# A graph network's dense adjacency: bf16 one-hots in batches of 16, weights in three parts

**Profile.** One profiled execution on the slowest core, in us unless ns is written; L12 is line 12 of the kernel. 1 busy time (PEld: TensorE's weight loads), 2 busy tenths in 40 slices (PEclk: granted clock), 3 DMA queues, 4 the chain that ended last, 5 costly groups with the idle time before them and its releaser, 6 DMA issues. The chain is left out here.

```text
span 5296.0 us, 104176 instructions
## 1 busy us (share of the span) xinstructions
PE 4163.3 (79%) x32481; PEld 3983.2 (75%) x32481; DVE 3159.7 (60%) x14923; ACT 1958.1 (37%) x5254; POOL 1902.4 (36%) x1741
## 2 busy tenths in 40 slices
PE   5999999999979999899975666666666666666666
PEld 5999999999969999899963666666666666666664
DVE  7999999999940000200034666666666666666666
ACT  3333333333330001100022555555555555555554
POOL 2001333001200000000003776767767676767760
PEclk9999999999989999999986888888888888888887
DMA  4322323223257775577723322222222222222221
GB/s 147 129 107 120 127 101 127 114 114 126 100 196 282 281 289 233 224 278 289 281 108 81 74 72 68 70 69 71 72 68 71 68 71 68 70 70 71 71 65 54
DMA packets 185326, 674.61 MB, mean 127 GB/s; under 512 B 49600, under 2 KB 133429, under 8 KB 166226
## 3 DMA queue, kind: packets, MB, share of 16 engines
q1 hardware_dynamic: 124978, 549.73, 27.1%
q0 software_dynamic: 55984, 120.52, 9.8%
q10 hardware_dynamic: 4080, 0.54, 0.1%
HBM read 503.56 MB, written 167.08 MB: 127 GB/s over the span
## 5 line engine op out<-in xcount | busy, mean ns | idle before, releaser
L599 POOL DMA_INDIRECT arena<-att_rows,idx_all x1612 | 1611.0, 999 | 767.6 <-issue 457.8
L645 PE MATMUL bank<-arena 128*128 128x128 f32 (+1 forms) x14406 | 1754.2, 277 | 4.7 <-PEq L570 4.7
L645 PEld LDWEIGHTS bank<-arena 128*128 128x128 f32 x14406 | 1680.7, 193 | 5.1 <-issue 5.1
L1663 PE MATMUL bank<-work,arena 128*128 128x128 f32 x3224 | 570.1, 332 | 825.2 <-DVE mid L1486 781.7
L1663 PEld LDWEIGHTS bank<-work,arena 128*128 128x128 f32 x3224 | 491.1, 233 | 851.1 <-ACT work L1573 427.2
L774 DVE TENSOR_SCALAR work<-iota_blk,scratch 128x98 f32<-128x98 f32 x3125 | 994.5, 318 | 0.0
L844 PE MATMUL bank<-work 128*128 128x98 f32 x6250 | 850.1, 282 | 83.5 <-DVE work L774 74.5
L844 PEld LDWEIGHTS bank<-work 128*128 128x128 f32 x6250 | 784.5, 197 | 110.8 <-DVE work L774 99.0
L773 DVE TENSOR_SCALAR work<-iota_blk,scratch 128x128 f32<-128x128 f32 x3125 | 849.6, 272 | 6.8 <-PE bank L844 5.5
L907 ACT COPY arena<-bank 128x392 f32<-128x392 f32 x782 | 379.4, 485 | 941.2 <-PE bank L844 941.2
L628 DVE BATCH_NORM_STATS2 stats<-mid 128x6 f32<-128x128 f32 (+1 forms) x147 | 42.5, 289 | 1110.0 <-ACT mid L686 1110.0
(11 more groups left out here) (210 smaller groups left out, 4942.7 us busy)
## 6 DMA issues: line engine op xcount, KB each, us to landing
arena<-adjacency SPq DMA_DIRECT2D x98, 3136.0 KB, 10.4
adjacency<-arena SPq DMA_DIRECT2D x49, 3136.0 KB, 9.8
scratch<-in_edge_attr SPq DMA_DIRECT2D x402, 128.0 KB, 2.1
arena<-att_rows,idx_all POOLq DMA_INDIRECT x1612
att_rows<-work SPq DMA_DIRECT2D x25, 128.9 KB
work<-in_x SPq DMA_DIRECT2D x25, 125.0 KB
x_rows<-work SPq DMA_DIRECT2D x25, 125.0 KB
work<-x_rows SPq DMA_DIRECT2D x25, 125.0 KB
```

Source lines behind the costliest of these rows:

```text
L599: pool.indirect_dma_start(out=out_rows[:, j, 0:width], out_offset=None, in_=table, in_offset=bass.IndirectOffsetOnAxis(ap=chunk_idx[:, j:j ...
L645: ins = nc.tensor.matmul(agg_bank[b % 2][:, 0:n], h_nodes[:, i, :], source[:, i, 0:n], start=(i == 0), stop=False)
L1663: ins = nc.tensor.matmul(bank[4 + d][:, 0:P], rows[:, u, j, 0:P], prob_turned[:, d, j * P:(j + 1) * P], start=(j == 0), stop=(j == J - 1))
```

**Old kernel.**

- time, median of 3 runs: 5310.08 us (5309.78 to 5315.28)
- profiled execution, its own time: 5297.77 us
- span of the profile: 5296.0 us
- PE busy (TensorE): 4163.3 us, 79%
- DVE busy (VectorE): 3159.7 us, 60%
- ACT busy (ScalarE): 1958.1 us, 37%
- POOL busy (GpSimd): 1902.4 us, 36%
- mean granted TensorE clock: 0.905 of full

**Computes.**

```python
for i in range(L):                       # L = 3
    agg = jax.ops.segment_sum(h[src] * w[:, None], dst, num_segments=N)
    x = h + agg
    x = jax.nn.relu(_bn(x @ W0s[i], bn1_g[i], bn1_b[i]))
    x = x @ W1s[i]
    x = jax.nn.relu(_bn(x, bn2_g[i], bn2_b[i]))
    h = _bn(x, bn3_g[i], bn3_b[i])
    ...
```

**Change tried.** The one-hots are bf16 and are made for 16 pairs at a time, each by one tensor_tensor of VectorE in place of 16 tensor_scalar: the pair's number within the batch is the innermost axis, so that TensorE reads the columns of one pair 16 elements (32 bytes) apart. The f32 weight is split into three bf16 numbers whose sum is the weight, and the high one-hot is multiplied by each. TensorE adds three bf16 matmuls in PSUM in place of one f32 product. A batch is four groups, and two batches are buffered. Columns used by the general path alone are made there now, and scratch buffers of the attention move.

```diff
-RING = 5
+BATCH = 16
+PER_BATCH = BATCH // GROUP
...
+        def split_weights(dve, s, k):
+            cols, n = staged_cols[:, s % 2], SPLITS * s
+            if k == 0:
+                dve.wait_ge(staged, s + 1)
+                ins = nc.vector.tensor_tensor(rest, exact, cols[:, 2:4, :], ALU.subtract)
+            elif k == 1:
+                dve.wait_ge(split, n + 1)
+                ins = nc.vector.tensor_copy(cols[:, 4:6, :], rest)
...
+                pool.iota(low_iota[:, :, :], pattern=[[1, P], [0, BATCH]], base=0, channel_multiplier=0,
+                          allow_small_or_imprecise_dtypes=True)
+                pool.iota(high_iota[:, :, :], pattern=[[P, HI], [0, BATCH]], base=0, channel_multiplier=0,
+                          allow_small_or_imprecise_dtypes=True)
...
+                def build_batch(dve, q):
+                    s, c = divmod(q, P // BATCH)
+                    cols = staged_cols[:, s % 2, :, c * BATCH:(c + 1) * BATCH]
+                    if c == 0:
+                        dve.wait_ge(split, SPLITS * (s + 1))
+                    if q >= 2:
+                        dve.wait_ge(group_done, PER_BATCH * (q - 1))
+                    high = high_hot[:, q % 2]
+                    nc.vector.tensor_tensor(high, high_iota[:, :, :], bcast(cols[:, 1, :], 1, HI),
+                                            ALU.is_equal).then_inc(high_ready, 1)
+                    nc.vector.tensor_tensor(low_hot[:, q % 2], low_iota[:, :, :], bcast(cols[:, 0, :], 1, P), ALU.is_equal)
+                    dve.wait_ge(high_ready, q + 1)
+                    for k in range(3):
+                        part = cols[:, 2 + 2 * k:4 + 2 * k, :]
+                        ins = nc.vector.tensor_tensor(
+                            pair_hot[:, q % 2, k].rearrange("p (h d) w -> p h d w", d=PAIR), bcast(high, 2, PAIR),
+                            bcast(part, 1, HI), ALU.mult)
+                    ins.then_inc(batch_ready, 1)
...
-                                for g in range(NGROUP):
...
-                                    for j in range(min(GROUP, NPAIR - g * GROUP)):
-                                        c = k * GROUP + j
-                                        low, mark = onehots(g, j)
-                                        nc.vector.tensor_scalar(low, iota_lo, cols[:, 0, c:c + 1], None, ALU.is_equal)
-                                        ins = nc.vector.tensor_scalar(mark, iota_mark, cols[:, 1, c:c + 1],
-                                                                      cols[:, 2, c:c + 1], ALU.is_equal, ALU.mult)
-                                    ins.then_inc(pair_ready, 1)
+                                for q in range(NBATCH):
+                                    s, c = divmod(q, P // BATCH)
+                                    build_batch(dve, q)
...
                                             for j in range(min(GROUP, NPAIR - g * GROUP)):
-                                                low, mark = onehots(g, j)
-                                                ins = nc.tensor.matmul(whole[:, :, j * PAIR:(j + 1) * PAIR], low,
-                                                                       mark.rearrange("p (h d) -> p h d", d=PAIR),
-                                                                       start=True, stop=True)
+                                                w = turn * GROUP + j
+                                                for k3 in range(3):
+                                                    ins = nc.tensor.matmul(
+                                                        whole[:, :, j * PAIR:(j + 1) * PAIR], low_hot[:, q % 2, :, w],
+                                                        pair_hot[:, q % 2, k3, :, w].rearrange("p (h d) -> p h d", d=PAIR),
+                                                        start=(k3 == 0), stop=(k3 == 2))
                                             ins.then_inc(group_done, 1)
```

More of the change, by code:

```diff
@@ L69, in gnn_program @@
     NWIDE = -(-N // WIDE)
+    NBATCH = -(-NPAIR // BATCH)
     assert N % (BLK * BS) == 0 and FE * 2 == P and CH > SLOTS and NSUPER >= 3 and LAST > P
@@ L92, in gnn_program @@
         idx_all = sb("idx_all", [P, CH, J], I32)
-        dst_col = sb("dst_col", [P, CH, J], I16)
         dst_rel = sb("dst_rel", [P, CH, J])
-        w_col = sb("w_col", [P, CH, J])
         mid = sb("mid", [P, NP])
@@ L99, in gnn_program @@
         arena = sb("arena", [P, ARENA])
-        scratch = sb("scratch", [P, 4096])
+        scratch = sb("scratch", [P, 2 * CHUNK + 18 * P + 12 * P])
         idx = sb("idx", [P, 1, J], I32)
@@ L103, in gnn_program @@
         wide_int = sb("wide_int", [1, 1], I32)
-        work = sb("work", [P, 5400])
+        low_iota = sb("low_iota", [P, P, BATCH], BF16)
+        high_iota = sb("high_iota", [P, HI, BATCH], BF16)
+        HOT = (P + HI + 3 * HI * PAIR) * BATCH // 2
+        work = sb("work", [P, max(5400, 2 * HOT + CHUNK + 3 * P // 2)])
         w0 = sb("w0", [P, LAYERS, P])
@@ L200, in gnn_program @@
         pair_ints = cut(2 * CHUNK, 2, KINDS * P, dt=I32, of=scratch).rearrange("p s (k n) -> p s k n", n=P)
[L201 to L206, removed]
+        SRC, DST, WGT, LOW_I, REL, LOW, HIGH, FIRST, SECOND = range(KINDS)
+        staged_at = 2 * CHUNK + 2 * KINDS * P
+        staged_cols = cut(staged_at, 2, 4 * P, of=scratch).rearrange("p s n -> p (s n)").bitcast(BF16).rearrange(
+            "p (s k n) -> p s k n", s=2, n=P)
+        exact, rest = (cut(staged_at + 8 * P + k * 2 * P, 2, P, of=scratch) for k in range(2))
+        hot = cut(0, 2, HOT).rearrange("p s n -> p (s n)").bitcast(BF16).rearrange("p (s n) -> p s n", s=2)
+        low_hot = hot[:, :, 0:P * BATCH].rearrange("p s (n w) -> p s n w", w=BATCH)
+        high_hot = hot[:, :, P * BATCH:(P + HI) * BATCH].rearrange("p s (n w) -> p s n w", w=BATCH)
+        pair_hot = hot[:, :, (P + HI) * BATCH:].rearrange("p s (k n w) -> p s k n w", k=3, w=BATCH)
+        junk = cut(2 * HOT, CHUNK).bitcast(BF16).rearrange("p (k n) -> p k n", k=2)
+        below_junk = cut(2 * HOT + CHUNK, 3 * P // 2).bitcast(BF16).rearrange("p (k n) -> p k n", k=3)
         runs_in = [sem(f"runs_in{k}") for k in range(2)]
@@ L211, in gnn_program @@
         starts_set, index_step, stage_turned = sem("starts_set"), sem("index_step"), sem("stage_turned")
-        staged, below_set, x_in = sem("staged"), sem("below_set"), sem("x_in")
-        STEPS = 7
+        staged, below_set, x_in, split = sem("staged"), sem("below_set"), sem("x_in"), sem("split")
+        STEPS, SPLITS = 6, 4
         dst_words = dst.rearrange("(e o) -> e o", o=1)
@@ L277, in index_pairs @@
                 after(dve, below_set, s - 1)
-                ins = nc.vector.tensor_scalar(ti[:, LO_I, :], ti[:, SRC, :], P - 1, None, ALU.bitwise_and)
+                ins = nc.vector.tensor_scalar(ti[:, LOW_I, :], ti[:, SRC, :], P - 1, None, ALU.bitwise_and)
             elif k == 1:
-                ins = nc.vector.tensor_scalar(ti[:, HI_I, :], ti[:, SRC, :], 7, 1, ALU.logical_shift_right,
-                                              ALU.logical_shift_left)
+                ins = nc.vector.tensor_scalar(t[:, REL, :], ti[:, DST, :], pair_node[:, s:s + 1], None, ALU.subtract)
             elif k == 2:
-                ins = nc.vector.tensor_scalar(t[:, REL, :], ti[:, DST, :], pair_node[:, s:s + 1], None, ALU.subtract)
+                dve.wait_ge(index_step, n + 1)
+                ins = nc.vector.tensor_copy(t[:, LOW, :], ti[:, LOW_I, :])
             elif k == 3:
                 dve.wait_ge(index_step, n + 1)
-                ins = nc.vector.tensor_copy(t[:, LO, :], ti[:, LO_I, :])
+                ins = nc.vector.tensor_tensor(t[:, HIGH, :], ti[:, SRC, :], ti[:, LOW_I, :], ALU.subtract)
             elif k == 4:
[L288 to L292, removed]
-            else:
-                dve.wait_ge(index_step, n + 6)
-                ins = nc.vector.tensor_tensor(t[:, FAR_COL, :], t[:, MARK, :], ti[:, HI_I, :], ALU.add)
+                dve.wait_ge(index_step, n + 2)
+                ins = nc.vector.scalar_tensor_tensor(t[:, FIRST, :], t[:, REL, :], 0.0, t[:, WGT, :], ALU.is_equal, ALU.mult)
+            else:
+                dve.wait_ge(index_step, n + 2)
+                ins = nc.vector.scalar_tensor_tensor(t[:, SECOND, :], t[:, REL, :], 1.0, t[:, WGT, :], ALU.is_equal, ALU.mult)
             ins.then_inc(index_step, 1)
@@ L301, in turn_pairs @@
             after(pe, staged, s)
-            for k, kind in enumerate((LO, FAR_COL, WGT)):
+            for k, kind in enumerate((LOW, HIGH, FIRST, SECOND)):
                 ins = nc.tensor.transpose(bank[3][:, k * P:(k + 1) * P], pair_rows[:, s % 2, kind, :], ident[:, :])
@@ L308, in stage_pairs @@
             act.wait_ge(stage_turned, s + 1)
+            after(act, split, SPLITS * s)
             if used is not None and s >= 2:
-                act.wait_ge(used, PER_SUPER * (s - 1))
```

(104 more changed lines are left out.)

**Predicted.** VectorE was taken to bound the loop before, TensorE after at 23 us a block. That removes 5.2 us x 49 blocks, about 255 us, giving 5060 us, range 4970 to 5520.

**After the run.** The kernel now needs 21.9% more time.

The kernel takes 6474.62 us (6452.95 to 6491.95, 4 runs) against 5309.93 us before (4 runs): 1.2194 times the time, 95% interval 1.2152 to 1.2236. It was forecast to become faster. The profiled execution spans 6450.9 us, 1154.9 us more than before, and nearly all of that lies in the loop that builds the matrix: the first of its matmuls starts at 70.3 us and the last at 2620.4 us, 2550 us, where it took 1412 us before (67.9 to 1479.9). What follows the loop took 3816 us before and takes 3831 us now.

A forecast was written before the change was run, and what follows sets the result against it.

The forecast's parts named there:

- the 0.058 us of the estimate: Loop's TensorE: each of 192 bf16 matmuls a block takes half an f32 instruction, 0.058 us, 11.1 us together.
- That VectorE sets the pace before and stops doing so: First layer's loop: VectorE paces at 0.44 us a pair, 28.2 us a block; afterwards about 17.2 us, off the path.
- That TensorE would then bound at 23 us a block: Loop after the change: aggregate 11.2 us, bf16 matmuls 11.1 us, plus small products, make 23 us a block on TensorE.
- the f32 rows' 1.08 ns: VectorE's f32 tensor_tensor: 272 ns for 128 columns, 686 ns for 512, so 1.08 ns an element; a batch 8.1 us.
- That the distance could cost at most as much as an f32 instruction: TensorE reading one-hot columns 32 bytes apart: if no faster than 0.11 us an instruction, 33.2 us a block, kernel 5550 us.
- The middle case: TensorE's bf16 matmuls in the loop at 0.08 us an instruction: the kernel gains only some 60 us.
- That the work ahead of the loop comes out even and the attention only moves its buffers: Ahead of the loop, fewer transposes and copies about offset new iotas and the weight split; attention changes only its buffers.

**Why the prediction was wrong.**

The forecast was 5060 us with a range of 4970 to 5520 us, and the kernel took 6474.62 us. The main cause is TensorE's read of its moving operand (the one whose columns stream past the loaded weights): the change lays the 98 columns of a pair's weighted one-hot 32 bytes apart, and each bf16 matmul then takes 0.183 us instead of the 0.058 us of the estimate. With that one operand read from adjacent elements, and all else left (the matrix then holds wrong weights), the matmul took 0.061 us and the kernel 5096.91 us.

- **That VectorE sets the pace before and stops doing so: right.** Its batch of 16 pairs was put at about 4.3 us: 7536 elements at the f32 rows' 1.08 ns and at double rate are 4.1 us, and the rest was not derived. The double rate was assumed without a row. It measured 4.27 us. The page "VectorE: DVE Perf Modes" of the Trainium skill, under "The perf-mode tier table", gives 1224 ns for a bf16 tensor_tensor of 2048 elements, and this trace's is of 1219 ns.
- **That TensorE would then bound at 23 us a block: the step that failed.** That TensorE bounds was right, its price was not. The forecast took 0.058 us for a bf16 matmul, half of an f32 instruction, as an estimate without a row, and added nothing for the 32 bytes. With both operands adjacent that would have been enough, for there the matmul took 0.044 us; as laid out it took 0.183 us. A block (64 pairs and the aggregate of one block) now has 192 bf16 matmuls of 0.183 us, 35.1 us, plus 11.4 us of f32 and some 0.7 us of small products: 47 us at the full clock, where the forecast had 23 and the kernel before took 28.9 (1412 us for 48.8 blocks).
- **That the distance could cost at most as much as an f32 instruction: wrong.** The distance was named as the strongest way to the slow side, so the mechanism was seen, but at 0.11 us a matmul and 5550 us. No row bounded it; 0.11 us was the f32 instruction's figure, not a bound. The range ended at 5520 us, below that case, though slower was given a chance of 0.30. (The middle case, 0.08 us a matmul, gains about 45 us by its own terms, not some 60.) In fact the pace was 0.178 us with the moving operand 32 bytes apart and the weights adjacent, and with both 16 bytes apart, about 1.8 ns a column; with the moving operand 8 bytes apart it was 0.093 us. The weights, 32 bytes apart too, were the lesser matter: making them adjacent alone took 0.183 to 0.178 us and the kernel to 6292.99 us.
- **What the forecast did not have at all: the clock.** In the loop the granted clock averaged 0.70 against 0.98 before, in turns of 0.50 and 1.00, with TensorE never idle. The bf16 matmuls kept their pace at either level, but the f32 products took 1.72 us instead of 0.91 us for eight. At the full clock the loop's 9375 bf16 matmuls at 0.183 us, its 4697 f32 instructions of the aggregate at 0.114 us and 284 small ones at about 0.12 us are some 2285 us; the loop took 2550 us. So of the 1138 us by which the loop grew, some 265 us are the clock's and the rest, about 870 us, the slower matmuls' own, by this estimate. That the slow reads bring the low clock is shown only as far as the two went together: from 440 to 960 us the clock was 1.00 throughout in the three kernels whose matmuls took 0.044, 0.061 and 0.093 us, and it fell to 0.50 at times in the two with 0.178 us, with means of 0.78 and 0.77 over their loops.
- **That the work ahead of the loop comes out even and the attention only moves its buffers: right in size.** The loop's first matmul starts 2.4 us later, and what follows the loop takes about 15 us more.
- **The idea of the change.** With adjacent operands, three bf16 matmuls per pair are cheap: 0.044 us each, 0.13 us a pair, against 0.22 us for the f32 product, and the kernel took 4958.15 us with a matrix of wrong weights. What fails is the layout that gives VectorE its double rate. Turning it around, so that VectorE writes with the distance and TensorE reads adjacent elements, gave the right matrix at 0.061 us a matmul, but each of VectorE's three products of a batch rose from 0.91 to 7.43 us and the kernel took 8621.17 us.

Open: whether some other arrangement gives both engines adjacent elements for the moving operand; none was tried. Whether the cost goes by pieces of 16 bytes or grows with the distance up to 16 bytes was not told apart. Why the clock falls was not isolated from the slow reads.

**What to carry to other kernels.**

When data are laid out so that the writer runs fast, price the reader from the same layout: TensorE's moving operand wants its columns adjacent. With bf16 columns 16 or 32 bytes apart it paid 1.8 to 1.9 ns a column here, at both levels of the clock. The weights forgave the same 32 bytes far more (0.061 us against 0.044 us a matmul, with 128 columns of weights), so if one operand must lie apart, let it be the weights. VectorE's writes did not forgive a distance either: 1568 elements written 196 bytes apart took 7.43 us against 0.91 us. And where no row shows an access pattern, the range must be open on that side; the largest duration in view is no bound for it.

**What the runs showed of the hardware that was not expected.**

- A bf16 matmul of 98 columns against 128 columns of weights: 0.044 us with both operands adjacent, 0.061 us with the weights 32 bytes apart, 0.093 us with the weights 32 and the moving operand 8 bytes apart, 0.178 us with both 16 bytes apart or with the moving operand alone 32 bytes apart, 0.183 us with both 32 bytes apart.
- The moving operand's 32 bytes cost 0.12 us a matmul (0.061 to 0.183), the weights' 32 bytes 0.017 us (0.044 to 0.061).
- At 0.183 us a matmul the pace is the same at granted clocks of 1.00 and 0.50 (2.19 and 2.21 us for twelve).
- The granted clock was 0.50 over tens of microseconds in which TensorE's matmul records leave no gap (52.00 of 52.00 us busy).
- VectorE wrote 1568 bf16 elements 196 bytes apart in 7.43 us, 4.7 ns an element, against 0.91 us adjacent: eight times, far more than the loss of a double rate.
